# Attention with an adjacency mask: a ring of seven key tiles instead of five, and a 2 KB scratch for dynamic DMAs

### What does this kernel compute?

```python
h = jnp.maximum(_layernorm(x, axis=-1), 0.0)
q, k, v = heads(h @ Wq + bq), heads(h @ Wk + bk), heads(h @ Wv + bv)
scores = jnp.einsum('bhqd,bhkd->bhqk', q, k) * scale
scores = jnp.where(adj[:, None] == 0, -jnp.inf, scores)
attn = jax.nn.softmax(scores, axis=-1)
out = jnp.einsum('bhqk,bhkd->bhqd', attn, v)
return x + out.transpose(0, 2, 1, 3).reshape(b, s, 512) @ Wo + bo
```

### What was edited?

Each key tile takes two slots (one per pair of heads) of 1024 four-byte numbers, 8 KB in each partition. The ring grows by two key tiles, 16 KB a partition, and the program is built with a scratch for dynamic DMAs of 2048 bytes a partition. Nothing else is edited.

```diff
-RING_KT = 5
+RING_KT = 7
...
-    nc = bacc.Bacc("TRN2", target_bir_lowering=False, num_devices=1)
+    nc = bacc.Bacc("TRN2", target_bir_lowering=False, num_devices=1, dynamic_dma_scratch_size=2048)
```

### Where does the old version spend its time?

The page is one execution under the profiler, slowest core; times in us unless marked ns, Lnnn a source line. Parts: engine busy times, 40 slices in busy tenths (PEclk is TensorE's granted clock), DMA queues, the critical chain, the costliest instruction groups (busy, mean ns, idle before and its releaser), DMA issues.

```text
span 1907.0 us, 34758 instructions
## 1 busy us (share of the span) xinstructions
PE 1800.2 (94%) x13360; PEld 763.6 (40%) x13360; DVE 1547.3 (81%) x1588; ACT 1490.9 (78%) x1772; POOL 1632.0 (86%) x763
## 2 busy tenths in 40 slices
PE   6889999999999999999999999999999999999987
PEld 4334434434344433444334444344434444344432
DVE  6688877988879887798877988789887888778876
ACT  5878887788867888679876789768887688877864
POOL 0898889898988989889889888998898989899984
PEclk9999999999999999999999999999999999999999
DMA  7635655556646456465573656645575464654421
GB/s 246 181 84 142 152 138 161 148 130 154 157 132 169 117 144 169 115 173 124 143 182 101 161 144 152 180 111 141 130 185 144 129 161 126 156 157 117 121 65 46
DMA packets 176697, 271.12 MB, mean 142 GB/s; under 512 B 19856, under 2 KB 118288, under 8 KB 168592
## 3 DMA queue, kind: packets, MB, share of 16 engines
q1 hardware_dynamic: 166736, 203.50, 36.4%
q0 software_dynamic: 8928, 65.02, 17.3%
q10 hardware_dynamic: 864, 0.34, 0.1%
HBM read 153.43 MB, written 50.33 MB: 107 GB/s over the span
## 4 chain that ended last, share of the span: by engine, by line
PE 31%; issue 23%; DMA 15%; DVE 13%; POOL 11%; ACT 6%; SPq 0%; DVEq 0%; POOLq 0%; ACTq 0%
DMA acc<-ring 15%; POOL acc L1316 10%; DVE ring L1092 10%; PE ps L778 8%; PE ps L765 8%; PE ps L747 4%; PE ps L817 4%; PE ps L740 3%; ACT ring L928 3%; PE ps L733 3%; DVE stats L1127 1%; PE ps L788 1%; ACT x_in L983 1%; ACT k_part L940 0%; DMA ring<-x 0%
## 5 line engine op out<-in xcount | busy, mean ns | idle before, releaser
L1092 DVE SCALAR_TENSOR_TENSOR ring<-mask,ps 128x1024 f32<-128x1024 uint8 x1024 | 1206.9, 1214 | 275.0 <-PE ps L765 206.5
L928 ACT ACTIVATE ring<-ring 128x1024 f32<-128x1024 f32 x1024 | 1070.6, 1053 | 343.8 <-DVE ring L1092 325.9
L1316 POOL TENSOR_TENSOR acc<-acc,ring 128x1024 f32<-128x1024 f32 x380 | 907.3, 2420 | 0.0
L1316 POOL TENSOR_TENSOR acc<-ring 128x1024 f32<-128x1024 f32 x252 | 601.2, 2411 | 193.3 <-ACT ring L928 146.2
L765 PE MATMUL ps<-q_stack,k_stack 128*128 128x512 f16 x2048 | 606.0, 383 | 75.9 <-DVE ring L1092 70.6
L778 PE MATMUL ps<-ring,v_sb 128*32 128x512 f32 x4096 | 483.0, 600 | 1.1 <-DVE o_raw L1146 1.1
L765 PEld LDWEIGHTS ps<-q_stack,k_stack 128*128 128x128 f16 x2048 | 159.0, 98 | 410.4 <-DVE ring L1092 209.4
L778 PEld LDWEIGHTS ps<-ring,v_sb 128*32 128x32 f32 x4096 | 121.0, 111 | 291.8 <-issue 261.9
L817 PE MATMUL ps<-acc,ones 128*32 128x512 f32 x1008 | 136.8, 616 | 0.0
L740 PE MATMUL ps<-wv_lo,hT_hi 128*128 128x128 f16 x1008 | 98.8, 219 | 0.0
L740 PE MATMUL ps<-wv_hi,hT_lo 128*128 128x128 f16 x1008 | 98.8, 219 | 0.0
(11 more groups left out here) (95 smaller groups left out, 1558.3 us busy)
## 6 DMA issues: line engine op xcount, KB each, us to landing
acc<-ring POOLq DMA_DIRECT2D x62, 1024.0 KB, 9.2
x_in<-x SPq DMA_DIRECT2D x172, 256.0 KB, 4.4
edges<-adjT SPq DMA_DIRECT2D x128, 256.0 KB, 4.5
q_stack<-q_parts SPq DMA_DIRECT2D x256, 128.0 KB, 3.2
k_stack<-k_parts SPq DMA_DIRECT2D x256, 128.0 KB, 3.3
q_parts<-q_part SPq DMA_DIRECT2D x128, 128.0 KB, 1.8
k_parts<-k_part SPq DMA_DIRECT2D x128, 128.0 KB, 1.9
out<-x_in SPq DMA_DIRECT2D x60, 256.0 KB, 4.4
```

The lines of the kernel that those rows point to most:

```text
L928: nc.scalar.activation(tile, tile, ACT.Exp, scale=SCALE / UP / UP).then_inc(s["prob_ready"], 1)
L1092: nc.vector.scalar_tensor_tensor(out=ring[:, slot_of(V, kt, pair), :].rearrange("p (a n) -> p a n", n=HALF), in0=mask[:, kt:kt + 1, half * ...
L1316: nc.gpsimd.tensor_tensor(acc[:, group, pair, :], first_of, ring[:, slot_of(V, kt, pair), :], ALU.add).then_inc(s["sum_done"], 1)
```

### What were the times without the change?

| | before |
|---|---|
| median of 3 runs | 1911.45 us (1904.93 to 1918.63) |
| the profiled execution, its own time | 1908.89 us |
| its span in the profile | 1907.0 us |
| TensorE matmuls busy | 1800.2 us (94%) |
| GpSimd busy | 1632.0 us (86%) |
| VectorE busy | 1547.3 us (81%) |
| ScalarE busy | 1490.9 us (78%) |
| `acc<-ring` DMA (62 of them), median from issue to landing | 9.2 us |
| TensorE's granted clock | 0.991 |

### What did the forecast say?

TensorE was taken to bound most of the span, busy 1800 of 1907 us. About 45% of its 70.6 us wait for masked scores, 31 us, was to be won: 1880 us, 8 times in 10 between 1852 and 1914.

### What happened to the run time?

The edit saved 0.7% of the run time.

| | before | after |
|---|---|---|
| median of 20 runs each | 1911.81 us (1904.63 to 1922.3) | 1901.83 us (1884.94 to 1921.57) |
| ratio, with its 95% interval | | 0.993 (0.9908 to 0.9951) |
| the profiled execution's span | 1907.0 us | 1890.5 us |

The change makes the kernel faster by 0.7% by the ratio, 13 us; the medians lie 10 us apart (1911.81 - 1901.83). Forecast were 31 us, so a third to less than a half of it came. The ratio is taken over the fast runs alone, and two of the 20 runs of the changed kernel (1915.42 and 1921.57 us) count as slow. The spread of the times doubles. The profiled execution of the changed kernel took 1892.95 us, the third fastest of its 20.

The account below looks back on a forecast made before the run.

Parts of the forecast that it names:

- VectorE's waits for the ring: Masking on VectorE: its waits, 50.1 us behind the DMA's add and 12.1 us behind GpSimd's sums, would go almost wholly.
- 45% of the 70.6 us: TensorE's wait for masked scores: about 45% of its 70.6 us, taken as 31 us, would be won.
- These 31 us: Whole kernel: the part of TensorE's wait for masked scores taken as won, 31 us, giving 1880 us.
- a late landing of the DMA: Denominator A on TensorE: it waits for the DMA's landing itself, so a late one stops TensorE; no size given.
- A change that only moves waits: TensorE, busy 1800 of 1907 us: moving waits between the other engines can win at most its idle time.
- A sweep that the chain of DMA and denominator sets: Landing, masking, two score matmuls, denominator: at most 1.83 us (1.23 + 0.60) won a sweep, 71 us over 27 + 12 sweeps.
- The smaller scratch: DMA issue on GpSimd, 0.87 us: should cost nothing, with one such DMA in flight per sweep of some 29 us.
- The way to the slower side: Little scratch makes the DMA's issue double, 62 times 0.87 us, gain lost: about 1965 us; slower by over 1%: chance 0.07.

### Why was the prediction wrong?

Forecast were 1880 us, 31 us less than before, with a range of 1852 to 1914 us. Measured were 1901.83 us, 10 us less by the medians and 13 us by the ratio (0.993, 0.9908 to 0.9951). The time lies in the range, but the gain is a third to less than a half of the forecast; the change within 1% that came had been given a chance of 0.35, one of over 1% to the faster side 0.58.

A sweep is one pass over the 8 key tiles for four heads and half of a graph's queries; there are 64, 8 in each of graphs 0 to 7. In a sweep VectorE's masking writes scores into the ring, and a DMA adds the exponentials of key tile 4 from the ring to an accumulator. With five slots a masking of the next sweep had to wait until that DMA had read its slot.

The main cause: the deeper ring takes away a wait of the expected size, and VectorE, no longer held by it, is held up beside GpSimd's unbroken runs of sums instead. The instruction that suffers most there is the subtraction that makes `oT_lo`, the low half of the attention's output (line 1150). With a reduction in its place (which leaves out the low half, so it measures the cost and is no replacement), the ring of seven took 1868.8 us and the ring of five 1896.99 us: the ring is then worth 28 us, or 1.5%. With the subtraction it is worth 10 us by the medians, or 0.7% by the ratio. So 15 to 18 us of the gain were given back by the collision (0.8% of 1912 us, or 28.2 - 10.0 us).

The profiled executions agree. With seven slots the reduction shortens the span from 1890.5 to 1871.3 us, with five slots from 1907.0 to 1901.6 us: 13.8 us more with seven. In the changed kernel the first sweep of graph 2 took 39.97 us where its fellows took 31.2 to 31.9, and the last two sweeps 37.7 and 32.4 us (the very last up to the end of its last masking). With the reduction the same three took 31.07, 29.9 and 28.6 us, together about 20 us less. The spread of the times points the same way: 1884.94 to 1921.57 us for the changed kernel in 20 runs, 1864.92 to 1873.84 us with the reduction in 6.

Two things are not shown. The profiled execution of the changed kernel was one of its fastest, and no trace shows where one of 1902 us loses more. And the reduction takes away the short delays of the subtraction (up to 3 us) along with the long ones, so what each kind gives back over many executions isn't parted.

Point by point:

- VectorE's waits for the ring would go almost wholly. Right for the DMA's add, 50.1 us to none; wrong for the 12.1 us behind GpSimd's sums, which are 12.1 us after the change, in 7 waits instead of 12.
- TensorE would get back about 45% of the 70.6 us that it stood for masked scores, taken as 31 us (45% is 31.8). That wait fell by 33.7 us, to 36.9. That the size fits is luck, as 45% was a guess and the sweeps behind it were counted wrongly (see below). The kernel before without the DMA's add and its waits has 36.2 us of it, at 1889.72 us (0.988 of before), which shows that the DMA's add was what five slots were short for.
- These 31 us would be the gain in time. This is the step that failed. Within its 45% the prediction allowed for a late landing of the DMA, but it put at nothing what VectorE, freed, would meet beside GpSimd. New waits of TensorE came for 8.9 us (the output projection behind `k_part`, which VectorE makes right after the subtraction), 6.7 us (behind `oT_lo` itself) and 7.0 us (the denominators of the softmax behind the DMA and a sum, 5.9 + 1.1), together 22.6 us. The long subtractions are behind 7.6 us of the first and all of the second. And behind the wait of 7.6 us the granted clock was 0.50 for 3.5 us.
- A change that only moves waits would win at most TensorE's idle time. Not strictly: of the 16.5 us between the profiled spans, 10.2 us are idle time (106.8 to 96.6 us) and 6.3 us matmul time (1800.2 to 1793.9 us), at a mean granted clock of 0.993 instead of 0.991.
- A sweep that the chain of DMA and denominator sets would win at most 1.83 us, in 39 sweeps. Wrong in its shape, and 12 of the 39 were waits behind GpSimd's sums, not behind the DMA. The gain lies in the first sweep of a graph, to a smaller part in the second and the last. In the first it was up to 3.6 us, in part because the clock no longer fell: in graph 6 it was 2.52 us, of which 1.58 us were matmul time at a granted clock of 1.00 instead of 0.95. The other five of eight sweeps kept their length within 0.1 us in the means over graphs 1 to 6 (27.74 us in both kernels for the third); TensorE's mean idle time in them is 0.0 to 2.0 us in either kernel.
- A late landing of the DMA would now stop TensorE itself. It did, 5.9 us in 6 waits.
- The smaller scratch would cost nothing. With the small scratch and five slots the kernel took 1911.83 us, 0.9996 of before (0.9969 to 1.0023), with 0.87 us for an issue of the DMA, as before.
- The way to the slower side was sought in that scratch. What was lost lay elsewhere, in VectorE's changed place in time beside GpSimd.

How the collision works, as far as the traces show it: the subtraction reads `o_raw` and `oT_hi` from SBUF. With GpSimd idle it takes 1.28 us, and mostly 2.1 to 3.0 us where it gets in behind a sum of GpSimd. In the kernel before as in the changed one, 23 of the 31 took over 1.4 us, so five slots don't keep the two apart. What is new is that a few miss several turns: in the changed kernel VectorE twice got in only when GpSimd ran out of work, after 10.54 and 8.97 us. Without the DMA's add, with five slots, it took 11.03 us at worst. In the three traces with five slots, the DMA's add and this instruction or its form with one SBUF input, none took over 2.98 us.

The Trainium skill, "SBUF — State Buffer", section "Who interferes with whom", states that a VectorE instruction with two SBUF inputs contends with a GpSimd instruction that reads SBUF. The Trainium skill also states there that `tensor_reduce` on trn2 doesn't contend. The trace agrees on both, with 1.28 against 10.54 us for the subtraction and 1.21 us flat for the reduction. The same page of the Trainium skill, section "SBUF: two separate sides", has whichever starts first hold the shared ports for its whole instruction while the other blocks. By that rule the wait would end with the sum that is running, after 2.4 us at most by the length of a sum here, an estimate. The trace shows VectorE blocked through five GpSimd instructions, and the measurement decides.

What stays open: why VectorE gets in at the next boundary between two GpSimd instructions in most cases and stays blocked through five or more in others, and in which sweeps the subtraction costs the ring of five its 1.0%. In the profiled executions with five slots, which lie only 5.4 us apart, the second sweeps of graphs 1 to 7 are 1.0 us shorter with the reduction in the mean, and the first sweeps 1.2 us longer.

### What carries over to other kernels?

A wait that is removed may also have set when two engines meet: before its time is booked as gain, look at what the freed engine will run next, and beside what. In a kernel like this one, VectorE instructions with two operands in SBUF (and the form with one operand and two scalars, which waited up to 10.19 us here) belong where GpSimd has a gap, not into a run of back-to-back GpSimd work. And count the sweeps in which the bounding engine has idle time at all, sweep by sweep: the total of a wait says neither where it can be won nor whether it is won whole.

### What did the runs show of the hardware that was not expected?

- One VectorE instruction of 1.28 us (a subtraction of two SBUF operands) took up to 11.03 us beside GpSimd work that left no gap, and another of 0.68 us took 6.14 us. The form with one SBUF input and two scalars (806 ns alone) took up to 10.19 us. The masking, with one operand in PSUM, kept to 1181 to 1224 ns in every trace.
- The granted clock fell to its lower level, 1.2 of 2.4 GHz, while TensorE stood idle, and stayed there for the first matmuls behind the wait. Three stretches of the changed kernel: the long wait of 7.64 us, and what followed it (us, busy times, clock):

```profile
502.00:509.70 7.70, 0.06 (x1) 0.03 (x1) 7.70 (x3) 0.00 (x0) 5.81 (x4) 0.79 0.00 0
509.70:513.20 3.50, 3.50 (x9) 1.27 (x10) 2.77 (x3) 2.36 (x3) 0.87 (x1) 0.50 0.56 155
513.20:516.00 2.80, 2.80 (x15) 1.21 (x14) 2.01 (x2) 1.69 (x3) 0.00 (x0) 0.98 0.97 224
```

  TensorE's 9 matmuls in 3.50 us at 0.50, against 15 in 2.80 us at 0.98, show what the lower clock costs on top of the wait.
- A scratch of 2 KB a partition was enough for 62 DMAs of 1 MB from SBUF to SBUF, one in a sweep, at an unchanged 0.87 us an issue and 9.4 against 9.2 us to the landing.
